# Decoder layer on eight cores: query blocks of 256, 384, 448 and 512 (mirrored for batch 1), two max tiles ahead of the loop, fewer idle matmuls, another order at the start

**Trace summary.** The page is one execution under the profiler, slowest core; times in us unless marked ns, Lnnn a source line. Parts: engine busy times, 40 slices in busy tenths (PEclk is TensorE's granted clock), DMA queues, the critical chain, the costliest instruction groups (busy, mean ns, idle before and its releaser), DMA issues.

```text
span 163.8 us, 2718 instructions; the slowest of 8 cores (162.9 to 163.9 us)
## 1 busy us (share of the span) xinstructions
PE 157.1 (96%) x966; PEld 140.3 (86%) x966; DVE 115.9 (71%) x218; ACT 95.7 (58%) x146; POOL 47.1 (29%) x71
## 2 busy tenths in 40 slices
PE   8889988989999999999999999999999999999994
PEld 5578767879999999999888888889999999999873
DVE  1557668868966788778885779777985675557463
ACT  3016857765788658574857585756643666875300
POOL 3703980443244299920000000001400094000020
DMA  5999820000000000061000014013000000000000
GB/s 93 246 288 258 211 65 0 4 2 0 0 2 4 0 2 0 5 161 31 0 1 0 0 30 126 2 62 94 0 0 0 0 4 0 0 13 2 0 4 13
DMA packets 8221, 7.05 MB, mean 43 GB/s; under 512 B 3957, under 2 KB 7248, under 8 KB 8208
## 3 DMA queue, kind: packets, MB, share of 16 engines
q1 hardware_dynamic: 8208, 6.88, 16.8%
HBM read 5.35 MB, written 0.11 MB: 33 GB/s over the span
## 4 chain that ended last, share of the span: by engine, by line
PE 89%; DVE 4%; ACT 3%; issue 1%; POOLq 0%; POOL 0%
PE banks L1092 31%; PE banks L1129 29%; PE banks L957 9%; PE banks L1029 7%; PE banks L945 3%; PE banks L1002 2%; PE banks L990 2%; PE banks L926 1%; PE banks L1038 1%; ACT pr_hi L651 1%; PE banks L1052 1%; ACT banks L653 1%; DVE xn L689 1%; DVE acc L781 1%; ACT G L617 1%
## 5 line engine op out<-in xcount | busy, mean ns | idle before, releaser
L651 ACT ACTIVATE pr_hi<-banks 128x768 fp32r<-128x768 f32 (+2 forms) x50 | 40.6, 812 | 41.3 <-PE banks L1092 41.3
L727 DVE TENSOR_REDUCE maxes<-banks 128x1 f32<-128x482 f32 x69 | 44.5, 654 | 16.1 <-PE banks L957 15.6
L874 DVE TENSOR_TENSOR pr_lo<-banks,pr_hi 128x768 fp32r<-128x768 f32 (+3 forms) x43 | 38.5, 895 | 6.4 <-ACT banks L653 6.2
L653 ACT ACTIVATE banks<-banks 128x768 f32<-128x768 f32 (+2 forms) x44 | 35.5, 808 | 0.0
L1092 PE MATMUL banks<-q_lo,cT_hi 96*128 96x384 f32 (+1 forms) x96 | 26.8, 360 | 0.4 <-DVE pr_lo L874 0.4
L957 PE MATMUL banks<-cT_hi,q_hi 96*128 96x482 f32 x69 | 26.4, 384 | 0.4 <-ACT q_hi L621 0.4
L1129 PE MATMUL banks<-pr_hi,cN_hi 128*97 128x384 f32 (+1 forms) x96 | 26.7, 345 | 0.0
L1092 PE MATMUL banks<-q_hi,cT_hi 97*128 97x384 f32 (+1 forms) x96 | 25.6, 348 | 0.0
L1092 PE MATMUL banks<-q_hi,cT_lo 96*128 96x384 f32 (+1 forms) x96 | 25.3, 344 | 0.0
L1129 PE MATMUL banks<-pr_hi,cN_lo 128*96 128x384 f32 (+1 forms) x88 | 23.8, 344 | 0.0
L1129 PE MATMUL banks<-pr_lo,cN_hi 128*97 128x384 f32 (+1 forms) x88 | 23.8, 344 | 0.0
(11 more groups left out here) (129 smaller groups left out, 152.5 us busy)
## 6 DMA issues: line engine op xcount, KB each, us to landing
cT_raw<-in_ctxT SPq DMA_DIRECT2D x2, 568.5 KB, 10.1
cN_raw<-in_ctx SPq DMA_DIRECT2D x2, 528.0 KB
wqk<-in_wqk SPq DMA_DIRECT2D x2, 448.0 KB, 7.6
wvo<-in_wvo SPq DMA_DIRECT2D x2, 448.0 KB, 11.5
G_st<-G SPq DMA_DIRECT2D x2, 192.0 KB, 3.1
o_st<-o_sb SPq DMA_DIRECT2D x2, 150.0 KB, 2.5
r_st<-rrow SPq DMA_DIRECT2D x2, 150.0 KB, 3.8
q_hi<-negmax SPq DMA_DIRECT2D x18, 0.5 KB, 2.1
```

The source lines that it names most:

```text
L651: nc.scalar.activation(pr_hi[:, s % RING, part, 0:width], pair[:, part, :], ACT.Exp, scale=float(DH) ** -0.5).then_inc(hi_done, 1)
L653: nc.scalar.activation(full[:, part, :], pair[:, part, :], ACT.Exp, scale=float(DH) ** -0.5).then_inc(exp_done, 1)
L727: nc.vector.tensor_reduce(maxes[n][:, t, p:p + 1], here[:, 0:PW], AX.X, ALU.max).then_inc(misc_free, 1)
L874: low = nc.vector.tensor_tensor(pr_lo[:, r, part, 0:width], full, pr_hi[:, r, part, 0:width].bitcast(F32), ALU.subtract)
```

**Starting point.**

- median of 3 runs (range): 166.02 us (165.66 to 182.5)
- the profiled execution: its own time, its span: 165.73 us, 163.9 us
- spans of the eight cores: 162.9 to 163.9 us, granted clock 1.000 on all
- busy, share of span: PE 96%, PEld 86%, DVE 71%, ACT 58%, POOL 29%
- chain that ended last: PE 89%, DVE 4%, ACT 3%
- exponential of a pair, 768 columns, mean: L651, L653: 812 ns, 808 ns (x50, x44)
- low part of a pair, 768 columns, mean: L874: 895 ns (x43)
- reduction of a max piece, 482 columns: L727: 654 ns (x69), 44.5 us in all
- matmul of scores, 384 columns, mean: L1092: 344 to 360 ns (x288)

**Computes.**

```python
# x (16, 100, 128), ctx (16, 1444, 96); 16 heads of 64
x = x + self_attn(layernorm(x))                  # one head of 128, rope, causal
z = layernorm(x)
q = (z @ Wq).reshape(B, Nq, h, dh); k = (ctx @ Wk).reshape(B, Nk, h, dh); v = (ctx @ Wv).reshape(B, Nk, h, dh)
attn = softmax(einsum('bqhd,bkhd->bhqk', q, k) / sqrt(dh))
x = x + einsum('bhqk,bkhd->bqhd', attn, v).reshape(B, Nq, h * dh) @ Wo + bo
x = x + round_clip(layernorm(x) / scale) * scale @ (ternary_weight - 1).T + bias
```

**Patch.** The widths become 256, 384, 448, 512 (batch 1: 512, 448, 384, 256), so that the first block has two tiles instead of three; the tile count stays 13. The two early tiles take banks 0 to 2 and 3 to 5, and the row transposes go to banks 2 and 3. The products `g` 2 and 3 move from before the loop to step 6 of it, the self attention of batch 1 moves four steps later, the `max` fills are spread anew, and the idle matmuls become 19 (from 26) ahead of T1, 3 (from 8) ahead of T2 and 6 (from 5) between the row transposes. ScalarE converts the context (`high_T`) ahead of all folds, and VectorE's `aggregate(0, 1)` comes ahead of `normalize(0, 0)`.

```diff
--- before.py
+++ after.py
@@ -37,10 +37,9 @@
     NT = FULL * P + ROWS
     GROUP = 4 * S
     NG = Q // GROUP
-    NB = 4
-    SLIM, WIDEST = 3 * P, Q - 3 * (NB - 1) * P
-    BLOCKS = [[(i * SLIM, SLIM) for i in range(NB - 1)] + [(Q - WIDEST, WIDEST)],
-              [(0, WIDEST)] + [(WIDEST + i * SLIM, SLIM) for i in range(NB - 1)]]
+    WIDTHS = [2 * P, 3 * P, 448, 4 * P]
+    NB, WIDEST = len(WIDTHS), 4 * P
+    BLOCKS = [[(sum(widths[:i]), width) for i, width in enumerate(widths)] for widths in (WIDTHS, WIDTHS[::-1])]
     BSTEPS = NCH // 2
     STEPS = NB * BSTEPS
     LAG = 2
@@ -63,7 +62,7 @@
     QMAX = 127.0
     SP = 64
     FLT_MAX = 3.4028234663852886e38
-    assert B == 2 and NCH % 2 == 0 and STEPS % RING == 0 and STEPS % 2 == 0 and H % 4 == 0 and WIDEST <= 512
+    assert B == 2 and NCH % 2 == 0 and STEPS % RING == 0 and STEPS % 2 == 0 and H % 4 == 0 and sum(WIDTHS) == Q
     assert sum(keys for _, keys, kind in COPIES if kind == "lo") == REST and ROWS <= P
     assert LOW_AT == sum(keys for _, keys, _ in COPIES[:2]) and COPIES[0][1] == COPIES[2][1] == REST
 
@@ -167,7 +166,8 @@
         FILLS = len(RINGED)
 
         FOLDS = 4
-        TBANKS = [3, 0]
+        TBANKS = [0, 3]
+        assert EARLY == 2
 
         block = stack.enter_context(nc.Block())
 
@@ -214,11 +214,11 @@
 
         START = [("T1", 0, 0), ("QK", 0, 0), ("T1", 1, 0), ("S", 0, 0), ("V", 0, 0), ("PT", 0, 0),
                  ("AO", 0, 0), ("T2", 0, 0), ("q", 0, 0), ("q", 0, 1), ("g", 0, 0), ("g", 0, 1),
-                 ("g", 0, 2), ("g", 0, 3), ("row", 0, 0), ("row", 0, 1)]
+                 ("row", 0, 0), ("row", 0, 1)]
 
         AHEAD = {"QK": slice(0, 2 * S), "V": slice(2 * S, 2 * S + D)}
 
-        ROW_TILES = [(0, EARLY - 1), (EARLY - 1, EARLY)]
+        ROW_BANKS = [ST + 2, ST + 3]
 
         AT = [[[] for _ in range(STEPS)] for _ in range(B)]
         def put(b, s, what, n, j=0):
@@ -231,20 +231,22 @@
                 s = steps[i * len(steps) // len(items)]
                 put(s // STEPS, s % STEPS, "max", n, j)
 
-        for s, what in ((1, "S"), (3, "PT"), (4, "AO"), (7, "T2")):
+        for s, what in ((5, "S"), (7, "PT"), (8, "AO"), (11, "T2")):
             put(0, s, what, 1)
-        spread(0, 3, 6, [0, 0, 1, 1, 2, 2, 3, 3, 4])
-        for j, s in ((2, 3), (3, 7)):
+        spread(0, 2, 5, [0, 0, 1, 1, 1, 2, 2, 3, 3])
+        put(0, 4, "neg", 0, 1)
+        for j, s in ((2, 5), (3, 8)):
             put(0, s, "q", 0, j)
-        put(0, 4, "neg", 0, 1)
-        spread(0, 6, 9, range(5, 9))
-        spread(0, 9, 13, range(9, 15))
-        spread(1, 0, 4, range(15, 21))
-        spread(1, 4, 7, range(21, 27))
-        spread(1, 7, 10, range(27, 33))
-        spread(1, 10, 13, range(33, 39))
-        for j, s in enumerate((11, 12, 13, 14)):
+        for j in (2, 3):
+            put(0, 6, "g", 0, j)
+        spread(0, 5, 9, range(5, 10))
+        spread(0, 9, 13, range(10, 16))
+        for j, s in enumerate((12, 13, 14, 15)):
             put(0, s, "q", 1, j)
+        spread(1, 0, 4, range(16, 22))
+        spread(1, 4, 8, range(22, 28))
+        spread(1, 8, 11, range(28, 33))
+        spread(1, 11, 13, range(34, 38))
         for s, what in ((12, "y"), (19, "T3"), (20, "F")):
             put(1, s, what, 0)
         for j, s in enumerate((9, 10, 15, 16, 21, 22)):
@@ -263,6 +265,8 @@
         INPUT = {"QK": "T1", "V": "T1", "AO": "PT", "q": "T2", "F": "T3"}
 
         def bank_of(use):
+            if USES[use][0] == "row":
+                return ROW_BANKS[USES[use][2]]
             return MISC + use % 2 if use < NSTART else RINGED[(use - NSTART) % FILLS]
 
         def by_act(use):
@@ -528,10 +532,10 @@
             last_ones(0)
             split_N(0)
             split_q(1)
-            for n in POOL_LOW[:2]:
+            for n in POOL_LOW[:4]:
                 low_probs(n)
             power(1, 1)
-            for n in POOL_LOW[2:]:
+            for n in POOL_LOW[4:]:
                 low_probs(n)
             padding(1)
             last_ones(1)
@@ -617,21 +621,19 @@
                     nc.scalar.activation(G[0:DC, 4 * j:4 * j + 4, 0:D], here[0:DC, :].rearrange("p (h d) -> p h d", h=4),
                                          ACT.Copy).then_inc(act_free, 1)
                 else:
-                    cols = slice(*(t * P for t in ROW_TILES[j]))
+                    cols = slice(j * P, (j + 1) * P)
                     nc.scalar.activation(q_hi[0][DC:DC + 1, cols], here[DC:DC + 1, cols], ACT.Copy).then_inc(act_free, 1)
 
             self_exp(0)
-            fold(0)
-            fold(1)
             high_T(0)
-            fold(2)
-            fold(3)
+            for j in range(FOLDS):
+                fold(j)
             high_q(0, 0)
             take("q", 1)
             for part in range(PARTS):
                 high_N(0, part)
-            for j in range(NG):
-                take("g", j)
+            take("g", 0)
+            take("g", 1)
             take("row", 0)
             take("row", 1)
 
@@ -662,7 +664,7 @@
                         elif what == "g":
                             take("g", j)
                     if b == 0:
-                        if s == 2:
+                        if s == 6:
                             self_exp(1)
                         if 4 <= s < 4 + PARTS:
                             high_T(1, s - 4, PARTS)
@@ -806,7 +808,7 @@
             def first_max(t):
 
                 dve.wait_ge(max0_ready, t + 1)
-                nc.vector.tensor_reduce(neg_cols[:, t, DC:DC + 1], banks[:, TBANKS[t % 2]:TBANKS[t % 2] + PIECES, 0:PW],
+                nc.vector.tensor_reduce(neg_cols[:, t, DC:DC + 1], banks[:, TBANKS[t]:TBANKS[t] + PIECES, 0:PW],
                                         AX.XY, ALU.max, negate=True).then_inc(max0_done, 1)
 
             def ffn_constants():
@@ -822,8 +824,8 @@
             stats(0, 0, X[:, 0, :])
             aggregate(0, 0)
             stats(0, 1, X[:, 1, :])
+            aggregate(0, 1)
             normalize(0, 0, xn[0][:, :], X[:, 0, :], xn1_done)
-            aggregate(0, 1)
             consume("T1", 0, 0)
             normalize(0, 1, xn[1][:, :], X[:, 1, :], xn1_done)
             dve.wait_ge(turn_in_s, 16)
@@ -935,7 +937,8 @@
 
                 if what == "g":
                     return fill_g(j)
-                emptied(use)
+                if what != "row":
+                    emptied(use)
                 if what in INPUT:
                     freed(pe, USE[INPUT[what], n, 0])
                 if what == "q":
@@ -946,9 +949,8 @@
                                               start=True, stop=True)
                 elif what == "row":
 
-                    for t in range(*ROW_TILES[j]):
-                        pe.wait_ge(max0_done, t + 1)
-                        mm = nc.tensor.transpose(here[0:DC + 1, t * P:(t + 1) * P], neg_cols[:, t, :], ident[:, :])
+                    pe.wait_ge(max0_done, j + 1)
+                    mm = nc.tensor.transpose(here[0:DC + 1, j * P:(j + 1) * P], neg_cols[:, j, :], ident[:, :])
                 elif what == "max":
                     t, p = divmod(j, PIECES)
 
@@ -1046,10 +1048,10 @@
 
                     pe.wait_ge(cThi_done, 1)
                     pe.wait_ge(fold_done, FOLDS)
+                if TBANKS[t] <= SPARE < TBANKS[t] + PIECES:
                     pe.wait_ge(ahead_free, len(AHEAD))
-                at_least(pe, max0_done, t - 1)
                 for p in range(PIECES):
-                    mm = nc.tensor.matmul(banks[:, TBANKS[t % 2] + p, 0:PW], q_hi[0][0:DC, TILES[0][t]:TILES[0][t] + P],
+                    mm = nc.tensor.matmul(banks[:, TBANKS[t] + p, 0:PW], q_hi[0][0:DC, TILES[0][t]:TILES[0][t] + P],
                                           cT_hi[0][0:DC, PIECE_AT[p]:PIECE_AT[p] + PW], start=True, stop=True)
                 mm.then_inc(max0_ready, 1)
 
@@ -1063,7 +1065,7 @@
                     if s == 0:
                         pe.wait_ge(pad_done, 2 + b)
                     if b == 0 and blk == 0:
-                        pe.wait_ge(max0_done, 2)
+                        pe.wait_ge(max0_done, 1)
                     if (b, group) == (0, 1):
                         pe.wait_ge(qlo_done, 1)
                     else:
@@ -1074,8 +1076,6 @@
                         taken(pe, b * STEPS + s - 2)
                 if s in T_NEEDED and i == 1:
                     pe.wait_ge(cTlo_done, b * len(T_PIECES) + T_NEEDED[s])
-                if b == 0 and s == 1 and i == 0:
-                    pe.wait_ge(max0_done, EARLY)
                 if s % BSTEPS == 0 and i == 2:
 
                     if b == 0 and blk == 0:
@@ -1132,7 +1132,7 @@
                     mm.then_inc(pv_done, 1)
 
 
-            idle(26)
+            idle(19)
             pe.wait_ge(const_s, 2)
             fill("T1", 0, 0)
             idle(3)
@@ -1149,7 +1149,7 @@
             fill("AO", 0, 0)
             folds(0)
             folds(2)
-            idle(8)
+            idle(3)
             fill("T2", 0, 0)
```

(6 more changed lines are left out.)

**Forecast.** The prediction took TensorE to bound the loop, VectorE and TensorE's order the start. Start -3.5, loop work +1.7, stalls +0.6 and drain -0.3 sum to -1.5 us, from about 165.8 to 164.3 us, range 162.8 to 166.0.

**Effect.** New time over old: 0.9962, so close to no change.

| | before | after |
|---|---|---|
| median (lowest to highest), 20 runs each | 165.83 us (165.24 to 182.5) | 165.17 us (164.62 to 166.82) |
| profiled execution: its own time, span | 165.73, 163.9 us | 164.8, 162.9 us |
| PE, PEld, DVE, ACT, POOL busy | 96, 86, 71, 58, 29% | 96, 82, 71, 59, 28% |
| first complete scores start: latest core, median of the 8 cores | 24.92, 24.34 us | 21.42, 21.25 us |
| from there to the end of the last value product, median of the cores | 129.09 us | 131.68 us |

The ratio is 0.9962 (95% interval 0.995 to 0.9975): 0.4% or 0.66 us faster, clear of noise, and less than half of the 1.5 us that were forecast. Disturbed executions, such as the one of 182.5 us, are left out of the ratio. The last three lines of the table are read from the matmul starts of each core.

What follows compares the result with a forecast made beforehand.

Steps and rivals of the forecast that it cites:

- the paths: Ahead of the loop VectorE and TensorE's order set the time; from 40 us on TensorE, busy in the whole window.
- The first transpose (T1) 1.3 us sooner: Before the loop: seven fewer idle matmuls, 0.22 us each, let T1 start near 5.0 instead of 6.28 us, 1.3 us gained.
- the second cut (T2): Before the loop: fewer idle matmuls ahead of T2 gain another 0.4 us, until its input bounds it.
- 3.5 us for the whole start: Up to the `q_hi` scores: their start moves from 24.87 to near 21.4 us, about 3.5 us in all.
- The shorter series of early reductions: VectorE before the loop: two early reductions take 3.2 us where three took 4.80, 1.6 us less.
- 1.7 us of TensorE work put into the loop: In the loop: three max matmuls as fills, rather 0.6 us, and `g` 2 and 3, 1.1 us, add 1.7 us.
- no change of the total work: In the loop: the total of block columns, tiles and matmuls stays unchanged.
- 0.6 us of stalls on the narrow blocks: 256-wide steps: VectorE, with `max` reductions, is nearly level with TensorE in steps 0 to 4; stalls cost 0.6 us.
- 0.3 us from a shorter drain: At the end: the narrow last block drains 0.3 us sooner.
- The danger named: All twelve narrow steps: 256-wide matmuls pay a fixed 0.3 us a step, 3.6 us instead of 0.6, giving 167.3 us.

**Why the direction was right and the size was not.**

The forecast was 1.5 us, measured were 0.66. The main cause of the small gain: what the change gains by its new blocks and tiles it gives back in the loop, and no more is left than the shorter runs of idle matmuls give by themselves. With the idle counts of 19 and 3 alone in the kernel before, the time was 164.94 us; the whole change took 164.98 us on the same chip, and the kernel before 165.81. Against the run with the idle counts alone, the whole change starts its first complete scores 2.2 to 2.3 us sooner (21.25 and 21.10 us at the median core of two profiles, against 23.40) and has a loop 2.64 us longer (131.68 against 129.04), with a tail 0.1 us shorter. The change without the idle cuts was not run.

The forecast had the paths right: VectorE's reductions and TensorE's order ahead of the loop, TensorE in the loop. Its terms missed as follows. Start is the time up to the first complete scores, loop that from there to the end of the last value product, tail the rest.

- **The first transpose (T1) 1.3 us sooner with seven idle matmuls fewer, read from the slowest core, and 0.4 us more at the second cut (T2).** This step missed. On that core T1 moved by 1.2 us in the changed kernel. But before the change T1 started between 5.14 and 6.28 us by core, since the 26 idle matmuls passed from a spacing of 213 ns to one of about 112 at a different moment on each core, or not at all; the median moved from 5.70 to 5.10 us. With both idle cuts alone the first complete scores came 0.94 us sooner at the median core, and the time fell by 0.87, where 1.7 were forecast. A part goes to another wait: for the weights `wqk`, 0.4 us on one core before, 0.2 to 0.9 us on five cores in a second profile of the changed kernel, where the slowest core had the 0.9. The forecast took one core's distance, which was the largest, as the gain.
- **3.5 us for the whole start.** Right for the slowest cores of the first two profiles (24.87 to 21.42 us), too much for the median core (24.34 to 21.25, 3.1 us). In the second profile of the changed kernel the slowest core had its first complete scores at 21.66 us. The shorter series of early reductions gave its 1.6 us (4.80 to 3.24 us for VectorE). The whole start accounts for 0.4 us of the miss at the median core; its parts missed by more and made up for one another.
- **1.7 us of TensorE work put into the loop, and no change of the total work.** Near: it measured 1.53 (0.67 for three max matmuls, 0.86 for the G product at its own spacing). Another 0.24 us of work lies in the loop because the four score matmuls ahead of it are 256 wide now and no longer 384; that work left the start, and the total of the widths is indeed unchanged.
- **0.6 us of stalls on the narrow blocks, with VectorE near level in steps 0 to 4.** This step failed in place, and its sum was 0.8 us. The waits before 40 us rose by only 0.13 us in sum, but that sum hides an exchange of waits for which the forecast had no term. One of 0.69 us for VectorE's row maxima of batch 0 went. The one of the transpose of batch 1's self attention for a ScalarE exponential grew from 0.43 us (median of the cores) to 0.66, as that exponential now stands behind the copies of the moved G product. Short gaps around that product hold 0.35 us more. With the exponential one step earlier the loop fell from 131.68 to 131.00 us and the time to 164.29. The other 0.68 us came behind 120 us, in batch 1, where no stall had been placed by name: with batch 1's old blocks and old placing of the max pieces these waits fell from 0.99 to 0.33 us and the time to 164.48. About half of them stood in a block 384 wide, not in the narrow one.
- **0.3 us from a shorter drain.** Mis-sized: 0.1 us. The tail went from 9.97 to 9.84 us, and back to 9.95 with the old blocks of batch 1.
- **The danger named, a fixed cost of 0.3 us a step for 256-wide matmuls.** It isn't there. They start 0.119 us apart, against 0.175 for 384 columns; twelve of the former cost 1.42 us and the difference to the bare columns at 2.4 GHz (0.107 and 0.160) is about the same for both. The Trainium skill, TensorE: Matmul & The Clock Gate, Back-to-back issue gap, gives columns through 2.4 GHz plus 2.5 ns for an isolated warm matmul, and says that in a stream the weight loads set the distance too; in this stream it is 12 ns above at 256 columns and 19 ns at 512, and the measurement decides.

Taken together, at the median core: -3.1 for the start, +1.8 work, +0.8 waits, -0.1 tail, which makes -0.6 us, the measured 0.66; the forecast had -3.5, +1.7, +0.6 and -0.3. Every difference went the same way: 0.4 us in the start, 0.2 in the waits, 0.2 in the tail, 0.1 in the work. The time itself is that of the slowest core, where the first complete scores came 3.2 to 3.5 us sooner in the two profiles; so which core is late in the start still moves the result by 0.2 to 0.3 us.

One more result says how moved work is paid. With the moved G product cut by 0.65 us of TensorE time, the loop fell by 0.31 us as long as the transpose waited for ScalarE, and by 0.64 us once the exponential came earlier. The same cut was worth twice as much without the wait.

Open: of the 0.6 us that batch 1's new blocks cost, how much is the narrow last block and how much the placing of the max pieces; no run changed one without the other. The changes of order and banks in the start were not run apart, so their share of its 3.1 us is not known. Whether the new blocks and two early tiles are worth having when the exponential and batch 1's blocks are put right together was not tried either; each alone took 0.5 to 0.7 us off.

**What to carry to other kernels.**

Where filler matmuls stand ahead of an input on the path, look at every core, not at the slowest one: their length depends on when the clock rises. Read on the slowest core, cutting seven of them promised 1.3 us here; at the median core T1 moved by 0.6 us. When an operation moves into a loop, move its readers in thought too: here the copies of a 1.1 us product held another engine's queue for as long again, and the wait behind them cost 0.7 us beside the product itself. Waits that the old order had can also go, so count both kernels' waits and not only the new ones. And a TensorE that is busy 100% of a window can still hold most of a microsecond of waits; the distance between matmul starts shows them, busy time doesn't.

**What the runs showed of the hardware.**

- In the kernel before, the idle matmuls of 256 columns are first seen 110 to 114 ns apart (2.4 GHz) instead of 213 (1.2 GHz) at 3.91 us on core 1, at 4.5 on three cores, at 5.60 on core 0 and at 6.3 or later on the other three, though all issue matmuls from 0.78 us on; the granted clock of the windows shows 1.00 throughout, so the spacing has to be read. The Trainium skill, TensorE: Matmul & The Clock Gate, What's actually happening, says that the moment varies from run to run because it hangs on a phase that no kernel sets. The traces agree that it varies, and do not show the phase: core 5 changed at 4.49 us before, at 3.85 in the first profile after and at 3.89 in the second, core 2 at 4.55, 4.33 and 3.88.
- In this loop the spacing of fp32r matmuls was 0.1185, 0.175, 0.2045 and 0.232 us for 256, 384, 448 and 512 columns, 12 to 19 ns above the columns at 2.4 GHz, with a new weight load before each.
- The loop's length was the same on all eight cores within 0.1 us in six of the eight profiles (131.64 to 131.72 us in the changed kernel), so the spread of its spans, 162.4 to 162.9 us, came almost wholly from the first 21 us. In the kernel before it differed by 0.2 us, since the wait of the self attention transpose for ScalarE lasted from 0.38 to 0.61 us by core.
